# A third product with x1 as its weights, and row sums taken off the matrix's diagonal

**Profiler page.** How to read it: one execution, slowest core, us unless ns; L and a number is a source line. 1 busy time by engine, 2 the same in 40 slices (tenths; PEclk the granted TensorE clock), 3 DMA queues, 4 the chain that set the end, 5 groups by cost and what they waited for, 6 DMA issues and landing times.

```text
span 604.4 us, 10068 instructions
## 1 busy us (share of the span) xinstructions
PE 563.6 (93%) x3400; PEld 250.2 (41%) x3400; DVE 377.3 (62%) x688; ACT 279.0 (46%) x519; POOL 290.0 (48%) x474
## 2 busy tenths in 40 slices
PE   5359999999999999999999999899999999999993
PEld 5234444444444444444444444233433233333331
DVE  3999888888998888889888883557650000000045
ACT  2566886666678766666886663211121300000011
POOL 0566887777778777777876673700016000000023
PEclk9689999999999999999999999899999999999998
DMA  7999999999999999999999985269999999999992
GB/s 303 423 419 416 417 418 417 416 416 418 417 418 419 419 417 417 420 417 420 418 418 416 417 346 186 109 272 423 420 421 421 422 421 419 422 421 422 421 422 112
DMA packets 39053, 235.38 MB, mean 389 GB/s; under 512 B 4336, under 2 KB 4720, under 8 KB 15728
## 3 DMA queue, kind: packets, MB, share of 16 engines
q1 hardware_dynamic: 39024, 235.02, 94.7%
HBM read 233.69 MB, written 1.31 MB: 389 GB/s over the span
## 4 chain that ended last, share of the span: by engine, by line
DMA 47%; PE 45%; DVE 3%; issue 2%; POOL 1%; ACT 1%; SPq 0%; DVEq 0%; POOLq 0%
DMA scratch<-in_adj_rows 36%; PE acc L860 20%; DMA ring<-in_adj 9%; PE acc L812 9%; PE bank_a L780 6%; PE bank_v L780 6%; PE bank_y L759 1%; POOL scratch L437 1%; DMA ring<-in_x 1%; PE bank_v L901 1%; PE acc L909 1%; PE acc L752 1%; DVE e_ht L615 1%; PE bank_v L752 1%; DVE e_ht L610 1%
## 5 line engine op out<-in xcount | busy, mean ns | idle before, releaser
L437 POOL COPY scratch<-scratch 32x512 f32<-32x512 f32 x360 | 234.3, 651 | 101.8 <-DVE scratch L630 48.2
L502 ACT COPY scratch<-scratch 32x512 f32<-32x512 f32 x360 | 221.8, 616 | 20.4 <-DVE scratch L630 9.3
L812 PE MATMUL acc<-ring,y_sb 128*64 128x512 f32 x800 | 200.0, 597 | 1.2 <-DVE y_sb L661 1.2
L860 PE MATMUL acc<-ring,scratch 128*64 128x512 f32 x776 | 171.7, 597 | 2.0 <-DMA ring<-in_adj 1.4
L639 DVE COPY scratch<-scratch 32x512 f32<-32x512 f32 x240 | 145.9, 608 | 3.4
L630 DVE STREAM_TRANSPOSE scratch<-ring 128x2048 f32<-128x2048 f32 x60 | 138.6, 2311 | 5.9 <-DVE scratch L639 0.8
L780 PE MATMUL bank_v<-scratch,e_ht 128*64 128x256 f32 x800 | 101.7, 387 | 11.5 <-DVE scratch L639 7.6
L780 PE MATMUL bank_a<-scratch,e_ht 128*64 128x256 f32 x800 | 102.7, 387 | 6.2 <-DMA scratch<-in_adj_rows 5.6
L860 PEld LDWEIGHTS acc<-ring,scratch 128*64 128x64 f32 x776 | 54.4, 138 | 113.1 <-issue 104.9
L780 PEld LDWEIGHTS bank_v<-scratch,e_ht 128*64 128x64 f32 x800 | 57.1, 139 | 75.5 <-issue 34.8
L780 PEld LDWEIGHTS bank_a<-scratch,e_ht 128*64 128x64 f32 x800 | 57.3, 139 | 72.9 <-issue 38.6
(11 more groups left out here) (67 smaller groups left out, 202.6 us busy)
## 6 DMA issues: line engine op xcount, KB each, us to landing
ring<-in_adj SPq DMA_DIRECT2D x177, 1024.0 KB, 17.6
scratch<-in_adj_rows SPq DMA_DIRECT2D x80, 512.0 KB, 15.6
scratch<-in_adj SPq DMA_DIRECT2D x3, 1024.0 KB, 4.8
ring<-in_x SPq DMA_DIRECT2D x1, 1280.0 KB, 5.7
out_rows<-scratch SPq DMA_DIRECT2D x5, 256.0 KB, 2.0
scratch<-in_x SPq DMA_DIRECT2D x1, 1024.0 KB, 4.8
scratch<-in_x SPq DMA_DIRECT2D x1, 256.0 KB, 2.6
columns_sb<-in_columns SPq DMA_DIRECT2D x1, 181.5 KB, 5.6
```

The lines of the kernel that those rows point to most:

```text
L437: last = nc.gpsimd.tensor_copy(quadrant_column(made_unit(n), r, q), quadrant_column(blocks_of(n), q, r))
L502: last = nc.scalar.copy(quadrant_column(made_unit(n), r, q), quadrant_column(blocks_of(n), q, r))
L812: last = pe.matmul(acc[h * D:(h + 1) * D, c, :], y_sb[:, f * D:(f + 1) * D], piece(u, c, f, h), start=first and f == 0, stop=False, skip_g ...
L860: last = pe.matmul(acc[h * D:(h + 1) * D, c, :], weights[:, f * D:(f + 1) * D], early_piece(c, f, h) if early else piece(u, c, f, h), star ...
```

**Starting point.**

- median of 3 runs: 604.66 us (603.42 to 605.24)
- the profiled execution's own time: 606.29 us
- its span in the trace: 604.4 us
- TensorE busy: 563.6 us (93%)
- VectorE busy: 377.3 us (62%)
- ScalarE busy: 279.0 us (46%)
- GpSimd busy: 290.0 us (48%)
- DMA over the span: 235.38 MB, mean 389 GB/s

**Computes.**

```python
u = par_u[0] * par_u[1] * (diag_u[:, None] * x[:2048] @ W_u) + x[:2048]
i = par_i[0] * par_i[1] * (diag_i[:, None] * x[2048:] @ W_i) + x[2048:]
e = concatenate([u, i])
h = adj @ (adj.T @ e)                                  # first and second product
out = (h - mean(h)) * rsqrt(var(h) + 1e-5) * gamma + beta + x
x1 = layernorm(x + out)
hid = tanh(concatenate([x1, t], axis=1) @ W1 + b1)     # the MLP
XB = x1 @ B.T
u_comm = adj @ XB - sum(adj, axis=1) * XB              # third product and row sums
result = layernorm(x1 + hid @ W2 + b2 + u_comm)
```

**Modification.** The third product's weights become the rows of x1 themselves: B is applied to the result `acc` when a chunk of it is turned at the end, the turn being a multiplication with B's blocks in the place of the identity. The row sums are taken off the diagonal of the matrix in SBUF: for each panel VectorE adds minus row sum times identity to the two 128 x 128 diagonal blocks, in the order of `OFF_BEHIND`, and the third product of that piece waits for it. The MLP's output goes to a bank of its own, is turned in blocks of 32 x 32 by VectorE and put in place by GpSimd, which also adds x1 and b2. `EARLY` goes from 3 to 4. The last chunk's sum is formed in PSUM by TensorE, and normalised from there.

```diff
+OFF_BEHIND = {1: list(range(PANELS - SLOTS, PANELS)), 3: [0], 4: [1], 5: [2, 3, PANELS - SLOTS - 1], 7: [4], 9: [5],
+              10: list(range(6, PANELS - SLOTS - 1))}
+OFF_ORDER = [panel for b in sorted(OFF_BEHIND) for panel in OFF_BEHIND[b]]
...
-EARLY = 3
+EARLY = 4
...
-        xb = scratch[:, 0:CHUNKS * BANK]
-        work = scratch[:, CHUNKS * BANK:(CHUNKS + 1) * BANK]
-        th = scratch[:, (CHUNKS + 1) * BANK:(CHUNKS + 2) * BANK]
+        b2_sb = y_raw[:, 0:D]
+        work = scratch[:, 0:BANK]
+        th = scratch[:, BANK:2 * BANK]
+        mlp_blocks = scratch[:, 2 * BANK:3 * BANK]
+        g_t = ring[:, 0:CHUNKS * BANK]
+        base = e_ht
         xrow_at = BUFFERS * PAIR + UNIT - BANK
         xrow = scratch[:, xrow_at:xrow_at + CHUNKS * BANK]
-        early_at = [BUFFERS * PAIR + (MADE_BUFFERS + v) * UNIT for v in range(MADE_BUFFERS)] + [(CHUNKS + 2) * BANK]
+        early_at = [BUFFERS * PAIR + (MADE_BUFFERS + v) * UNIT for v in range(MADE_BUFFERS)] + [
+            xrow_at - 2 * PIECE, xrow_at - PIECE]
...
+        def diagonal(panel, f):
+            c, t = divmod(panel, TILES)
+            at = t * GROUP + (f * HALVES + f) * P
+            if panel == PANELS - SLOTS - 1:
+                return scratch[:, early_at[c] + at:early_at[c] + at + P]
+            at += panel % SLOTS * PANEL + c * PIECE
+            return ring[:, at:at + P]
...
-            for c in [EARLY - 1] + list(range(EARLY - 1)):
+            for c in list(range(MADE_BUFFERS, EARLY)) + list(range(MADE_BUFFERS)):
...
+            sp.wait_ge(y_ready, PANELS)
+            sp.dma_start(b2_sb, lines[2 * D + 5:3 * D + 5].partition_broadcast(P)).then_inc(b2_loaded, 16)
...
-            pool.wait_ge(rowsum_ready, len(BATCHES))
-            pool.wait_ge(x1_turned, len(BATCHES))
-            pool.wait_ge(xb_copied, len(BATCHES))
-            pool.wait_ge(third_done, SLOTS * CHUNKS)
-            for n, c in enumerate(CHUNK_ORDER):
-                product = chunk(xb, CHUNK_ORDER[0])
-                nc.gpsimd.tensor_tensor(
-                    rows(product), rows(chunk(xb, c)),
-                    rowsum[:, c * ROWS8:(c + 1) * ROWS8].unsqueeze(2).to_broadcast([P, ROWS8, D]),
-                    ALU.mult).then_inc(scaled_xb, 1)
-                pool.wait_ge(scaled_xb, n + 1)
-                nc.gpsimd.tensor_tensor(chunk(xrow, c), chunk(xrow, c), product,
-                                        ALU.subtract).then_inc(base_ready, 1)
-                pool.wait_ge(base_ready, n + 1)
+            for c in range(CHUNKS):
+                pool.wait_ge(mlp_turned, c + 1)
+                for q, r in BLOCKS:
+                    last = nc.gpsimd.tensor_copy(
+                        chunk(base, c)[r * QUAD:(r + 1) * QUAD, :].rearrange("p (t q s) -> p t q s", q=QUADS,
+                                                                             s=QUAD)[:, :, q, :],
+                        mlp_blocks[q * QUAD:(q + 1) * QUAD, :].rearrange("p (t r s) -> p t r s", r=QUADS,
+                                                                         s=QUAD)[:, :, r, :])
+                last.then_inc(mlp_placed, 1)
+            pool.wait_ge(mlp_placed, CHUNKS)
+            pool.wait_ge(b2_loaded, 16)
+            for c in range(CHUNKS):
+                nc.gpsimd.tensor_tensor(chunk(base, c), chunk(base, c), chunk(xrow, c), ALU.add).then_inc(mlp_added, 1)
+                pool.wait_ge(mlp_added, c + 1)
+                nc.gpsimd.tensor_tensor(rows(chunk(base, c)), rows(chunk(base, c)),
+                                        b2_sb[:, :].unsqueeze(1).to_broadcast([P, ROWS8, D]),
+                                        ALU.add).then_inc(base_ready, 1)
+            pool.wait_ge(base_ready, CHUNKS)
...
+                    copy_ht(3)
+                    copy_ht(4)
                 else:
                     square_root(2 * b, tiles)
                     square_root(2 * b + 1, tiles)
-                act.wait_ge(x1_turned, b + 1)
-                nc.scalar.copy(chunk(e_ht, c)[:, t0 * P:t1 * P], bank_v[:, t0 * P:t1 * P]).then_inc(x1t_copied, 1)
...
-                panel = PANELS - 2 if c < EARLY else PANELS - 1
-                act.wait_ge(third_done, panel * CHUNKS + (EARLY if c < EARLY else 0) + c + 1)
-                nc.scalar.activation(chunk(e_ht, c), acc[:, c, :], ACT.Identity,
-                                     bias=b2_sb[:, 0:1]).then_inc(ut_copied, 1)
+                act.wait_ge(third_done, (PANELS - 2) * CHUNKS + (c + 1 if c < EARLY else CHUNKS + c + 1 - EARLY))
+                nc.scalar.copy(chunk(g_t, c), acc[:, c, :]).then_inc(gt_copied, 1)
...
+            def take_rowsums_off(panel):
+                k, u = divmod(panel, SLOTS)
+                if panel >= PANELS - SLOTS:
+                    dve.wait_ge(second_done, (PANELS - 1) * CHUNKS + 1)
+                elif panel == PANELS - SLOTS - 1:
+                    dve.wait_ge(early_landed[k], 16)
+                else:
+                    dve.wait_ge(landed[u][k], k * 16 + 16 * (CHUNKS + 1))
+                for f in range(HALVES):
+                    at = panel * HALVES + f
+                    last = nc.vector.scalar_tensor_tensor(
+                        out=diagonal(panel, f), in0=ident[:, :], scalar=rowsum[:, at:at + 1], in1=diagonal(panel, f),
+                        op0=ALU.mult, op1=ALU.add)
+                last.then_inc(rowsum_off, 1)
...
-                nc.vector.tensor_copy(rowsum[:, c * ROWS8 + t0 * HALVES:c * ROWS8 + t1 * HALVES],
-                                      last_feature(h_rows)).then_inc(rowsum_ready, 1)
+                nc.vector.tensor_scalar(rowsum[:, c * ROWS8 + t0 * HALVES:c * ROWS8 + t1 * HALVES],
+                                        last_feature(h_rows), -1.0, None, ALU.mult).then_inc(rowsum_ready, 1)
...
+                for panel in OFF_BEHIND.get(b, ()):
+                    take_rowsums_off(panel)
             for c in range(CHUNKS):
+                dve.wait_ge(mlp_done, HALVES * (c + 1))
+                if c > 0:
+                    dve.wait_ge(mlp_placed, c)
+                nc.vector.transpose(mlp_blocks, bank_a[:, :]).then_inc(mlp_turned, 1)
+                for panel in OFF_BEHIND.get(len(BATCHES) + c, ()):
+                    take_rowsums_off(panel)
+            dve.wait_ge(base_ready, CHUNKS)
+            for c in range(CHUNKS - 1):
                 dve.wait_ge(u_turned, c + 1)
-                dve.wait_ge(base_ready, CHUNKS)
-                nc.vector.tensor_tensor(chunk(xrow, c), (bank_a, bank_v, bank_y)[c % 3][:, :], chunk(xrow, c),
+                nc.vector.tensor_tensor(chunk(base, c), (bank_a, bank_v, bank_y)[c % 3][:, :], chunk(base, c),
                                         ALU.add).then_inc(z_ready, 1)
                 dve.wait_ge(z_ready, c + 1)
                 if c >= 2:
                     dve.wait_ge(z_normed, c - 1)
-                inverse_deviations(chunk(xrow, c), NORMS + c, ROWS8)
-            normalise(chunk(xrow, CHUNKS - 1), chunk(xrow, CHUNKS - 1), NORMS + CHUNKS - 1, ROWS8)
+                inverse_deviations(chunk(base, c), NORMS + c, ROWS8)
+            last = (bank_a, bank_v, bank_y)[(CHUNKS - 1) % 3][:, :]
+            dve.wait_ge(u_turned, CHUNKS)
+            dve.wait_ge(z_normed, CHUNKS - 2)
+            inverse_deviations(last, NORMS + CHUNKS - 1, ROWS8)
+            normalise(chunk(base, CHUNKS - 1), last, NORMS + CHUNKS - 1, ROWS8)
...
-            def turn_x1(b):
-                c, t0, t1 = BATCHES[b]
-                pe.wait_ge(normed, 2 * b + 2)
-                if b > 0:
-                    pe.wait_ge(x1t_copied, b)
-                turn_chunk(bank_v, xrow, c, x1_turned, t0, t1)
-            def x1_times_b(b):
-                c, t0, t1 = BATCHES[b]
-                pe.wait_ge(x1t_copied, b + 1)
-                if b > 0:
-                    pe.wait_ge(xb_copied, b)
-                times_blocks(bank_y, e_ht, c, bb, xb_ready, t0, t1)
+            def turn_x1(n):
+                pe.wait_ge(normed, 2 * (n + 2))
+                if n > 0:
+                    pe.wait_ge(x1t_copied, n)
+                turn_chunk(bank_v, xrow, CHUNK_ORDER[n], x1_turned)
...
-                elif part == 7:
-                    turn_x1(0)
-                elif part == 8:
-                    x1_times_b(0)
...
-                last.then_inc(third_done, 1)
-            def xb_of(c, u):
+                if not early:
+                    last.then_inc(third_done, 1)
+            def x1_of(c, u):
                 at = c * BANK + u * HALVES * D
-                return xb[:, at:at + HALVES * D]
+                return xrow[:, at:at + HALVES * D]
             def third_of_panel(k, u, weights):
                 for c in range(CHUNKS):
                     pe.wait_ge(landed[u][c], k * 16 + 16 * (CHUNKS + 1))
+                    if c == k:
+                        pe.wait_ge(rowsum_off, OFF_ORDER.index(k * SLOTS + u) + 1)
                     third_product(u, weights, c)
             for b in range(len(BATCHES)):
```

(126 more changed lines are left out.)

**Forecast.** From about 398 us the kernel was taken to be bound by the transfers reloading the matrix for the third product, at 421 GB/s. The terms -4.8 - 2.5 + 1.3 = -6.0 us gave 598.7 us, range 595.8 to 602.2.

**Effect.** Change in run time: -0.88%.

The changed kernel takes 599.36 us (median of 5 runs, 598.78 to 599.83) against 604.81 us (603.42 to 606.84), ratio 0.9912 with a 95% interval of 0.9893 to 0.9930: 5.45 us faster. The time lies in the range of the prediction, 0.7 us above its 598.7. The profiled executions lie further apart than the medians (spans 604.4 and 597.9 us), because that of before was one of the longer ones (606.29 us).

A forecast was written before the change was run, and what follows sets the result against it.

The forecast's parts named there:

- The start: Between second and third product: the third begins near 388.5 us instead of 393.27, its first slot free about 4.8 us sooner.
- The bytes: Second pass: a fourth piece is fetched in the idle stretch, so 76 not 77 load at full rate, 2.5 us less.
- The tail: End of the kernel: VectorE takes 11.2 us after the last landing, against 9.9 before, costing 1.3 us.
- Neither moves the end: Middle of the kernel: neither the MLP's turn nor removing the multiplications by B there changes the end time.
- A wait under 1 us that the transfers don't feel: Third product's fifth piece waits under 1 us for VectorE's first diagonal, due near 396.7; queued transfers don't feel it.
- The way to a slower kernel: Early start lost waiting for VectorE's first diagonals, later ones hold TensorE, serial tail costs 4 us: 606.5 us, chance 0.04.

**Why the prediction was right, and where a step of it failed.**

The kernel became 5.45 us faster (604.81 to 599.36 us); 6.0 had been forecast. The main cause is that the steps with B left the middle of the kernel, and with them the late start of the third product. The second pass is filled with transfers at 421 GB/s, so its end is its start plus the time of its bytes. With the first turn, the copies and the multiplications by B put back, all else as after the change, the kernel took 603.45 us, 4.1 us more.

- **The start: right.** The forecast said that x1 itself as the first weights lets the third product begin, and its first places in the ring come free, 4.8 us sooner, and that the end moves by as much. The third product was expected at 388.5 and began at 388.29 instead of 393.27 us, and the first reload was issued 5.9 us sooner. The first batch's old steps put back alone gave 603.61 us, 4.25 us more. In the profiled execution of that kernel TensorE's clock fell later than in that of the kernel before, and the third product began at 392.11: about a microsecond that depends on the execution. The kernels with the old start spread over 3.3 us and more (the kernel before from 602.38 to 606.84 us), those without it over 1.7 us at most.
- **The bytes: right in kind, 0.6 us smaller in the median.** A fourth piece fetched between the passes was put at 2.5 us. With three such pieces the kernel took 601.23 us, 1.9 us more, and its trace shows 2.4 us in the tail.
- **The tail: right.** VectorE was expected to take 11.2 us from the last landing instead of 9.9, because it may not begin on chunk 0 before the last diagonal it has to correct has landed. It took 11.0: 0.5 us for the diagonal, 2.96 us for each of four chunks and 3.6 us for the last, less the 5 us by which the diagonal piece lands ahead. With that diagonal left out the kernel took 598.06 us, 1.3 us less.
- **"Neither moves the end": wrong for the multiplications by B in the middle.** The step held that TensorE waits for transfers there anyhow. With the five later multiplications and their copies put back alone, the kernel took 600.90 us, 1.5 us more. The transfers fell to 320 to 365 GB/s from 404 to 410 us, as the sixth place in the ring came free too late: its reload was issued 12.6 us behind the first (11.2 us after the change), and the five queued pieces last 12.45 us. That TensorE works faster on average than pieces land (8.8 against 12.45 us for five) doesn't save it while only five places are free.
- **"A wait under 1 us that the transfers don't feel": true only with those steps gone.** The wait for the first diagonals took 1.25 us. With the later steps put back and this wait taken away (one panel's row sums left out) the kernel took 599.51 us: each alone leaves the sixth reload 11.1 to 11.2 us behind the first, within the five queued pieces, and both together don't. With the late start the wait isn't there, and the later steps add nothing (603.45 against 603.61 us). A kernel with neither wait was not run, so a small cost that both have alone isn't ruled out.
- **The way to a slower kernel: not taken.** It had the early start lost to the wait for the first diagonals, later diagonals that hold TensorE, and a tail 4 us longer. The wait took 1.25 us, a later one 1.3 us (at 567.80 us) with the rate still at 422 GB/s, and the tail grew by 1.1 us. Of its 606.5 us, 606.2 follow from the terms that were priced (604.66 - 2.5 + 4); the rest had no row.

From these runs the change adds up to -4.1 us (steps with B), -1.9 us (fourth early piece) and +1.1 us (the tail in the traces), -4.9 of the -5.45 us measured. The rest, 0.5 us, is less than the interval of the measured difference (about 1.1 us to either side). The two traces add up by themselves: the diagonal piece of panel 14 lands 5.2 us sooner (579.45 us against 592.10 - 3 x 2.49 = 584.6 us, an estimate from the last landing before), one piece less behind it makes 2.5 us, and the tail costs 1.1 us, so 6.6 us, and VectorE ends 6.5 us sooner (595.45 against 601.98). So the forecast of 6.0 us lies between the medians' 5.45 and the traces' 6.5. It is luck that the two steps that failed did not show in it: the kernel before has its late start, and so no first wait, and there the later multiplications add nothing; had the change kept them, they would have taken back 1.5 us.

That the MLP's turn by VectorE and GpSimd costs nothing was read from the trace and not tried: VectorE's part ends at 478.5 us and GpSimd's at 496.9 us, long before the 580 us at which the result is needed.

**What to carry to other kernels.**

Where a stage is filled with transfers into a ring, look at what holds the first release of a place, and at the gap between the releases of the first group and the second. The first reaches the end nearly in full; the gap costs once it outlasts the transfers that the first group has queued (12.6 us against 12.45 us here), however idle the engines are on average later. Two waits that each fit in that gap can overrun it together, so price them together. Before taking a wait off the tail, look for the chain that runs just behind it: here VectorE began 2.9 us sooner, and 0.8 us of that came back, as it then waited for TensorE's turn.

**What the runs showed of the hardware.**

After 2.74 us without work (385.74 to 388.48) the granted clock of TensorE in the kernel before was 0.59 from 388 to 390 us and 0.50, the lower level of 1.2 GHz, from 390 to 394; four matmuls of the second product took 1.97 us instead of 0.90. After the change the longest wait of TensorE between the passes was 1.25 us, and the clock stayed at 1.00.

With the first batch's old steps put back alone, the same wait of 2.75 us left the clock at 0.95 from 388 to 390, at 0.50 from 390 to 392 and at 0.69 from 392 to 394. The same instructions therefore began the third product 1.1 us sooner (392.11 us, against 393.21 us in the kernel with all steps with B put back, whose clock was 0.59 and then 0.50 up to 394 as before). The Trainium skill ("TensorE: Matmul & The Clock Gate", section "What's actually happening") has the clock at one of two levels, and the point of change dependent on the run; these runs agree, with 1.1 us between two executions, one of each kernel.
